# Three engines' code for further feed-forward steps, moved from the middle of their programs to the end

**Profiler page.** The page is one execution under the profiler, slowest core; times in us unless marked ns, Lnnn a source line. Parts: engine busy times, 40 slices in busy tenths (PEclk is TensorE's granted clock), DMA queues, the critical chain, the costliest instruction groups (busy, mean ns, idle before and its releaser), DMA issues.

```text
span 367.9 us, 5395 instructions
## 1 busy us (share of the span) xinstructions
PE 349.8 (95%) x1497; PEld 255.2 (69%) x1497; DVE 271.9 (74%) x457; ACT 238.1 (65%) x575; POOL 121.0 (33%) x112
## 2 busy tenths in 40 slices
PE   8999999999999999999999999999959799899996
PEld 5878777757888888888888886545646385577663
DVE  3899999968988988988888889812773834784223
ACT  3998898988787787877877874543314345653120
POOL 5523131307526526569627440000000000004861
PEclk9999999999999999999999999999787999999999
DMA  4121122660321313322312000000000100008911
GB/s 131 36 74 37 36 71 59 221 215 3 107 71 36 107 63 108 107 70 101 107 40 67 14 0 3 0 1 2 0 4 1 64 2 0 0 7 195 234 31 57
DMA packets 10602, 22.82 MB, mean 62 GB/s; under 512 B 2084, under 2 KB 3240, under 8 KB 10584
## 3 DMA queue, kind: packets, MB, share of 16 engines
q1 hardware_dynamic: 10144, 22.44, 20.0%
q10 hardware_dynamic: 440, 0.16, 0.2%
HBM read 15.32 MB, written 0.59 MB: 43 GB/s over the span
## 4 chain that ended last, share of the span: by engine, by line
PE 78%; ACT 10%; DVE 8%; issue 3%; POOL 1%; ACTq 0%; DVEq 0%; POOLq 0%
PE ps L1073 12%; PE ps L1199 7%; PE ps L1200 6%; PE ps L1194 6%; PE ps L1192 6%; PE ps L1193 6%; PE ps L1201 6%; PE ps L1393 4%; PE ps L1127 4%; PE ps L1116 4%; ACT junk L623 3%; PE ps L1230 2%; PE ps L1257 2%; PE ps L1374 2%; PE ps L1372 2%
## 5 line engine op out<-in xcount | busy, mean ns | idle before, releaser
L849 DVE TENSOR_TENSOR e_lo<-ps,e_hi 128x512 fp32r<-128x512 f32 (+1 forms) x102 | 69.9, 685 | 17.2 <-ACT ps L677 17.2
L676 ACT ACTIVATE e_hi<-ps 128x512 fp32r<-128x512 f32 (+1 forms) x102 | 60.7, 595 | 28.8 <-PE ps L1194 28.3
L852 DVE TENSOR_TENSOR e_sum<-ps,e_sum 128x512 f32<-128x512 f32 (+1 forms) x102 | 69.4, 680 | 0.0
L828 DVE TENSOR_REDUCE pmax<-ps 128x1 f32<-128x640 f32 (+1 forms) x80 | 61.8, 821 | 2.1 <-PE ps L1127 1.6
L677 ACT ACTIVATE ps<-ps 128x512 f32<-128x512 f32 (+1 forms) x102 | 60.9, 597 | 0.0
L526 POOL TENSOR_TENSOR e<-z 128x512 f32<-128x512 f32 x15 | 19.0, 1291 | 125.5 <-DMA z<-share_rows 120.6
L1127 PE MATMUL ps<-c_hi,y_hi 128*128 (+2 forms) x160 | 48.9, 386 | 3.8 <-ACT c_hi L596 2.3
L1194 PE MATMUL ps<-y_hi,w_lo 128*128 128x512 f32 x102 | 40.7, 399 | 0.0
L1192 PE MATMUL ps<-y_hi,w_hi 128*128 128x512 f32 x102 | 40.4, 396 | 0.0
L1193 PE MATMUL ps<-y_lo,w_hi 128*128 128x512 f32 x102 | 40.2, 395 | 0.0
L1199 PE MATMUL ps<-e_hi,cn_hi 128*128 128x512 f32 x100 | 39.7, 397 | 0.3 <-DVE e_lo L849 0.2
(11 more groups left out here) (232 smaller groups left out, 652.7 us busy)
## 6 DMA issues: line engine op xcount, KB each, us to landing
z<-share_rows SPq DMA_DIRECT2D x16, 256.0 KB, 7.4
c_in<-in_ctxT SPq DMA_DIRECT2D x10, 320.0 KB, 2.8
w_hi<-c_hi SPq DMA_DIRECT2D x10, 320.0 KB, 2.5
w_lo<-c_lo SPq DMA_DIRECT2D x10, 320.0 KB, 3.0
c_in<-in_ctx SPq DMA_DIRECT2D x10, 320.0 KB, 3.4
wm<-in_wmT SPq DMA_DIRECT2D x1, 768.0 KB, 4.5
wp<-in_wpT SPq DMA_DIRECT2D x1, 768.0 KB, 5.9
e<-in_e_win SPq DMA_DIRECT2D x1, 576.0 KB, 3.8
```

The source lines that it names most:

```text
L676: a.activation(e_hi[rows, buf, half(j)], bank, ACT.Exp)
L828: v.tensor_reduce(pmax[:, group, m:m + 1], ps[:, bank:bank + 2, 0:width], AX_XY, ALU.max)\
L849: v.tensor_tensor(e_lo[rows, buf, half(j)], bank, e_hi[rows, buf, half(j)].bitcast(F32), ALU.subtract).then_inc(p_ready, 1)
L852: v.tensor_tensor(e_sum[rows, half(j)], bank, e_sum[rows, half(j)], ALU.add)\
```

**Old kernel.**

| | us |
|---|---|
| Median of 3 runs (lowest to highest) | 369.95 (369.24 to 372.18) |
| The profiled execution's own time | 369.7 |
| Its span | 367.9 |
| TensorE matmul busy | 349.8 (95%) |
| VectorE busy | 271.9 (74%) |
| ScalarE busy | 238.1 (65%) |
| Chain that ended last | PE 78%, ACT 10%, DVE 8%, issue 3% |

**Task.**

```
x = x + attention(layernorm(x), ctx_1024)                # 1024 rows of x, 6404 rows of context, width 128
x = x + ffn(layernorm(x), Wm, Wp, Wc1, Wc2)              # up to three steps, see below
x = x + linear_attention(x, ctx_1024, ...)               # wq, wk, wv with layer norms, 16 heads, dense
x = x + mixture_of_experts(layernorm-ed x, ...)          # 16 experts, top 4, and a shared one

def step(carry, _):                                      # of ffn; scanned 3 times, first mask: features 0 to 511 of 1536
    h = relu(einsum(xc, Wm) * active)
    x_new = einsum(h, Wp)
    ck = relu(x_new.mean(rows) @ Wc1.T) @ Wc2.T
    new_mask = topk_mask(ck, 512)
    combined = clip(history + new_mask, 0, 1)
    novelty = (combined - history).sum() / 512
    done_next = done | (novelty < 0.7)
    x_out = where(done, xc, x_new)                       # once done, x stays
```

**Patch.** On each of the three engines the conditional block becomes a two-way branch to named blocks. The block for the usual case ("onward") is placed next in the program, and holds all that follows to the engine's end. The body for further steps stands behind it and jumps back to "onward". After its last instruction, each engine now jumps over that body to the end of its program. TensorE's part:

```diff
             pe.wait_ge(verdict, 1)
-            with pe.If(pe.value_load(go_on[0:1, 0:1]) > 0):
-                pe.wait_ge(ln_out, 3 * NH)
-                ffn_step(1, xn, FT, NH * FT0)
-                choose(1)
...
-                for j in range(NH):
-                    variance(2, j, j, again)
-                pe.wait_ge(again[4], NH)
+            fork = nc.cur_bb
+            pe.br_cond(pe.value_load(go_on[0:1, 0:1]) > 0, "pe_further", "pe_onward")
+            nc.switch_bb("pe_onward", parent=fork)
...
             for n in range(summed_by(UNITS * NH - 1), UNITS * NH):
                 sum_up(n)
+            pe.br("pe_out")
+
+            nc.switch_bb("pe_further", parent=fork)
+            pe.wait_ge(ln_out, 3 * NH)
+            ffn_step(1, xn, FT, NH * FT0)
+            choose(1)
...
+            pe.wait_ge(again[4], NH)
+            pe.br("pe_onward")
+            nc.switch_bb("pe_out", parent=fork)
```

More of the change, by code:

```diff
@@ L718, in _ @@
             act.wait_ge(verdict, 1)
[L719 to L726, removed]
+            fork = nc.cur_bb
+            act.br_cond(act.value_load(go_on[0:1, 0:1]) > 0, "act_further", "act_onward")
+            nc.switch_bb("act_onward", parent=fork)
             layer_norm(3, 4, 6, eps6)
@@ L762, in _ @@
                         a.activation(comb_t[:, half(j)], ps[0:NE, 6 + j, :], ACT.Copy).then_inc(comb_copied, 1)
+            act.br("act_out")
+            nc.switch_bb("act_further", parent=fork)
+            act.wait_ge(active_set, 1)
+            ffn_step(1, FT, NH * FT0)
+            copy_logits(1)
+            act.wait_ge(verdict, 2)
+            with act.If(act.value_load(go_on[0:1, 0:1]) > 0):
+                ffn_step(2, FT, NH * (FT0 + FT))
+            layer_norm(2, 4, 0, eps5, sems=again, link=chain_on(actc_on))
+            act.br("act_onward")
+            nc.switch_bb("act_out", parent=fork)
         @block.vector
@@ L955, in _ @@
             dve.wait_ge(verdict, 1)
[L956 to L977, removed]
+            fork = nc.cur_bb
+            dve.br_cond(dve.value_load(go_on[0:1, 0:1]) > 0, "dve_further", "dve_onward")
+            nc.switch_bb("dve_onward", parent=fork)
             for j in range(NH):
@@ L1065, in _ @@
                 v.tensor_tensor(x[:, half(j)], ps[:, 6 + j, :], x[:, half(j)], ALU.add).then_inc(fin_set, 1)
+            dve.br("dve_out")
+            nc.switch_bb("dve_further", parent=fork)
+            link_on = chain_on(dvc_on)
+            below_max(link_on, TOPK, FULL)
+            ranks(link_on)
+            v.tensor_scalar(active[:], rank[:, 0, :], TOPK - 0.5, None, ALU.is_lt).then_inc(active_set, 1)
+            dve.wait_ge(active_set, 1)
+            link_on(v.tensor_tensor(history[:], history[:], active[:], ALU.max))
+            logits(1, link_on)
+            below_max(link_on, 0, FULL)
+            ranks(link_on)
+            v.tensor_scalar(active[:], rank[:, 0, :], TOPK - 0.5, None, ALU.is_lt).then_inc(active_set, 1)
+            dve.wait_ge(active_set, 2)
+            link_on(v.tensor_tensor(joined[:], history[:], active[:], ALU.max))
+            link_on(v.tensor_tensor(joined[:], joined[:], history[:], ALU.subtract))
+            v.tensor_reduce(fresh[:], joined[:], AX_X, ALU.add).then_inc(fresh_set, 1)
+            dve.wait_ge(fresh_sum, 1)
+            v.tensor_scalar(go_on[:], ps[:, 7, 0:1], NOVEL * TOPK / P, None, ALU.is_ge).then_inc(verdict, 1)
+            dve.wait_ge(verdict, 2)
+            with dve.If(dve.value_load(go_on[0:1, 0:1]) > 0):
+                dve.wait_ge(xn_done, NH * 3)
+                v.memset(rank[:], 0.0)
+            layer_norm(2, 4, 0, eps5, y, sems=again, link=link_on)
+            dve.br("dve_onward")
+            nc.switch_bb("dve_out", parent=fork)
         @block.tensor
@@ L1299, in _ @@
             pe.wait_ge(verdict, 1)
-            with pe.If(pe.value_load(go_on[0:1, 0:1]) > 0):
-                pe.wait_ge(ln_out, 3 * NH)
-                ffn_step(1, xn, FT, NH * FT0)
-                choose(1)
[L1304 to L1309, removed]
-                for j in range(NH):
-                    mm(ps[:, 4 + j, :], center[:], x[:, half(j)], start=True, stop=False)
-                    mm(ps[:, 4 + j, :], center[:], xn[:, half(j)], start=False, stop=True).then_inc(again[0], 1)
-                for j in range(NH):
-                    variance(2, j, j, again)
-                pe.wait_ge(again[4], NH)
+            fork = nc.cur_bb
+            pe.br_cond(pe.value_load(go_on[0:1, 0:1]) > 0, "pe_further", "pe_onward")
+            nc.switch_bb("pe_onward", parent=fork)
             for j in range(NH):
@@ L1414, in _ @@
                 sum_up(n)
+            pe.br("pe_out")
[3 more added lines that the diff above has]
+            choose(1)
+            pe.wait_ge(fresh_set, 1)
+            one(ps[:, 7, 0:1], mean_w[:], fresh[:], fresh_sum)
+            pe.wait_ge(verdict, 2)
+            with pe.If(pe.value_load(go_on[0:1, 0:1]) > 0):
+                ffn_step(2, xn, FT, NH * (FT0 + FT))
+                pe.wait_ge(xn_done, NH * 3)
+            for j in range(NH):
+                mm(ps[:, 4 + j, :], center[:], x[:, half(j)], start=True, stop=False)
+                mm(ps[:, 4 + j, :], center[:], xn[:, half(j)], start=False, stop=True).then_inc(again[0], 1)
+            for j in range(NH):
+                variance(2, j, j, again)
+            pe.wait_ge(again[4], NH)
+            pe.br("pe_onward")
+            nc.switch_bb("pe_out", parent=fork)
 def kernel(**inputs):
```

**Forecast.** TensorE was taken to set the end around the branch: 3.3 us of earlier start plus 2.0 us of clock made 5.3, less a little taken back about 4.9, giving 365.0 us, range 363.4 to 368.2.

**After the run.** Faster: a run takes 1.0% less time than it did.

The kernel takes 365.17 us (median of 6 runs, 363.13 to 368.20) where it took 369.60 (6 runs, 367.41 to 372.18). The ratio is 0.990, with a 95% interval of 0.986 to 0.994. The profiled execution took 365.91 us.

The account below looks back on a forecast made before the run.

Parts of the forecast that it names:

- That the code behind the body was not at hand: TensorE at the verdict: its 3.88 us idle before the query projection is the jump over the long body.
- The forecast's rival: At the branch and VectorE's end: any two-way branch breaks code fetch, 3.9 us stays; 371.5 us; no chance of its own.
- The branch that is not taken, priced at VectorE's jump, 0.6 us: TensorE after the verdict: running straight on costs about 0.6 us, so the query projection starts near 271.7.
- The earlier start: TensorE's query projection: starts near 271.7 instead of 275.02, 3.3 us earlier.
- The clock, 2.0 us: TensorE behind the gap: without idle time the granted clock stays up, saving 1.0 us twice.
- The projection's own pair of matmuls: First query projection pair right after the gap: 2.08 us against 1.02 for the second half; saves 1.0 us.
- the key-value sums and the variance behind it: TensorE work behind the projection pair: without the gap saves 1.0 us together, by the same ratio in part.
- What takes some back: Layer norm and keep-busy matmuls: they take back a little of the 5.3 us, leaving about 4.9.
- That a jump at the end is hidden: Each engine's end: an added jump of up to 2.4 us is hidden, as the span ends at 367.9.

**Why the prediction was right, and where it was not.**

The main cause is TensorE's jump over the long body and the clock that fell while it stood still: from the write of the verdict to the matmuls with `kv_b` the kernel took 16.52 us before and 10.33 after. With TensorE's body alone moved to the end the kernel took 0.979 of the time before; with only ScalarE's and VectorE's moved it took 371.27 us against 369.65, and TensorE still sat idle for 3.92 us.

**That the code behind the body was not at hand: shown.** With the body still in the middle and still jumped over, but without its two feed-forward steps, TensorE went on 0.3 us after its register load, and the kernel took 365.71 us. The dear jump has a 16 KB block of instructions on a DMA queue in its gap; the short jump and the straight run have none on that queue. The Trainium skill says the same in "Runtime: NRT & Kernel Launch", section "Instruction fetch mechanics": a taken branch whose target lies outside the window already fetched has to wait for a DMA fetch of that page. The trace agrees, with 3.88 us idle for the long jump here and that block in the gap. The forecast's rival, that a two-way branch breaks the fetch whichever way it goes, fell: no idle time is left before the query projection.

**The branch that is not taken, priced at VectorE's jump, 0.6 us: over-priced.** The query projection started at 271.31, not near 271.7. The register load begins at 270.6 and takes 0.48 us, so the branch itself costs 0.2 us at most; the keep-busy matmuls ahead of it end only at 271.24. The earlier start was worth 3.7 us and not 3.3.

**The clock, 2.0 us: right in kind, a little small.** From the projection's start to the variance's end the stretch fell from 5.40 us (275.02 to 280.42) to 2.95 (271.31 to 274.26), so 2.45 us. The projection's own pair of matmuls saved 0.96, as forecast (1.0); the key-value sums and the variance behind it, put at 1.0 together, saved 1.49. That idle time is enough was shown by a wait in place of the jump: 3.14 us idle, and the next pair of matmuls took 1.94 us. With 13 filler matmuls in that place the pair took 1.02 us, though it started as late; the times of these two kernels, 368.26 us with the wait and 368.81 with the matmuls, do not show that gain. The two levels in the rows, 0.50 and 1.00 of full speed, are 1.2 and 2.4 GHz, as the Trainium skill has them in "TensorE: Matmul & The Clock Gate", section "Part 1: The HAM clock gate"; the trace agrees, since the pair takes 2.08 us at one and 1.02 at the other.

**What takes some back: too small, and for another reason.** The forecast took 0.4 us off for the layer norm and the keep-busy matmuls. Those took nothing: from the variance's end to the matmuls with `kv_b` both kernels take 6.51 us, and from there to the run of 34 matmuls behind the small transposes nothing moved but 0.01 us. Of the 6.19 us gained at the verdict, 1.65 us went to a second fall of the clock, some 27 us later, and 0.80 us to the end of the program, 2.45 us together. By the profiled pair 3.7 us remain, by the medians 4.4. That the total of 365.0 us came so close to the measured 365.17 is luck: two terms that were too small met a deduction that was too small.

**That a jump at the end is hidden: wrong.** The forecast set the length of a jump against the 2.4 us that the output takes to land, as if the two ran side by side without touching. In the full change the two output DMAs land 2.6 us after their issue and not 2.0, and a packet of instructions is on the queues meanwhile. With only TensorE's body moved there is no such packet in that stretch and the landing takes 2.0 us; with the other two moved it is 2.6 again. So ScalarE's and VectorE's part of the change costs about 0.6 to 0.8 us at the end, and brings nothing that shows in the time: VectorE's 0.48 us of idle time was off the path.

**Left open.** The second fall of the clock comes behind two groups of 16 small transposes. It needs neither TensorE's part of the change, since it also shows with TensorE's jump left in, nor idle time. In the one profile with 1.65 us of full-size matmuls added between the groups the clock stayed at 1.00; but it stayed there in the profile of the kernel before too, without them. So neither what makes it fall nor whether the change makes it more frequent can be said from one profile of each kernel. Only two lengths of the skipped body were tried; at which length the jump becomes dear is not known.

In the eight profiles the verdict is written between 267.7 and 270.8, in code that is the same in all kernels up to there. The clock has a part in that: from 256 to 264 it was 0.57 in the profiles of before and after, whose verdict is written at 270.4, and 1.00 in three of the others, with the verdict at 268.0 to 268.3. So up to 3.1 us between two profiles, and presumably a share of the scatter between runs, has nothing to do with the change.

**What to carry to other kernels.**

A long body that is usually skipped costs more than a branch when it stands in the way of the engine that sets the end: look for idle time put down to "issue" right behind a register load, and for an instruction packet on the DMA queues in the same stretch. Move the body behind the usual path on that engine alone, or shorten it; on engines that are off the path it can cost: here the output landed 0.6 us later, with code fetched at the end while it was on its way. And count idle time of TensorE twice: once for itself, here 3.7 us, and once for the matmuls behind it at half the clock, here 2.45 us. Compare profiles from the point of the change on: what came before it differed by up to 3.1 us here.

**What the runs showed that was not expected.**

TensorE's clock falls not only behind idle time. With PE counted busy throughout (2.00 of 2.00 us in each window of 2 us from 292 to 298 in the full change), the granted clock went to 0.50 behind the two groups of 32-by-32 transposes. That was so in six of the eight profiles, in which 34 matmuls took 11.91 to 13.17 us; in the kernel before they took 10.29. With seven more full-size matmuls between the groups, which cost 1.65 us, they took 10.30, and the mean granted clock was 0.991 to 0.993 in all four runs, where the six runs of the full change had 0.975 to 0.991; that mean also holds falls ahead of the verdict.

A transfer landed later when code was fetched beside it. The 0.52 MB of output landed in 2.0 us in the three profiles without a packet of instructions beside it, in 2.6 us in the four with one of 0.01 MB, and in 3.3 us in the one that had a second of 0.02 MB, the full change with 13 filler matmuls. That second packet came on the queue of the block in TensorE's gap, so a jump at TensorE's own end may have its price as well.
